# Excess products formed and clipped a cycle ahead, and halves of units placed by head around the score tiles

## The edit

Both excess products of cycle x + 1 are formed in cycle x: that of slot 0 in banks 4 and 5, by head, around the fourth score tile, that of slot 1 behind the fourth tile in banks 0 and 1. ScalarE clips both after the eight exponentials of cycle x, and GpSimd cuts them there in the causal layer. Both bases are formed in the row part: slot 0 by head around the first tile, slot 1 by head around the second. `base`, `excess` and `tops` take the second head first and signal each head by itself. The tiles have two orders now: level (heads alternate from the first product to the last) and staggered (the first head runs ahead by one product, with a half of a unit in the free place at either end). VectorE takes the maxima of both units at the start of its cycle, before its additions. The openings of the layers form the two excess products of cycle 0.

```diff
+
+    def unit_in(self, x, slot):
+
+        found = [(m, u) for sl, m, u in self.units_in(x) if sl == slot]
+        return found[0] if found else None
+
+    def topped(self, m, u, heads):
+
+        return self.NTOP * m + self.tops_to[u] + heads * len(self.units[u])
...
-                def scores(n, p, k, two, free=None):
+                def score(p, k, two, m, h2):
 
                     c, tiles = L.steps[k]
-                    j, q0, diag = tiles[two]
-                    keys = slice(j * P, (j + 1) * P)
-                    queries = slice(c * CH + q0, (c + 1) * CH)
-                    factors = ((Kh[p], Qh[p]), (Kh[p], Ql[p]), (Kl[p], Qh[p]), (auxK, auxQ[p]))
-
-                    def part(m, h2):
-                        kk, qq = factors[m]
-                        return mm(ps[:, 2 * two + h2, q0:CH], kk[head(h2), keys], qq[head(h2), queries], m == 0, m == 3)
+                    j, q0, _ = tiles[two]
+                    kk, qq = ((Kh[p], Qh[p]), (Kh[p], Ql[p]), (Kl[p], Qh[p]), (auxK, auxQ[p]))[m]
+                    ins = mm(ps[:, 2 * two + h2, q0:CH], kk[head(h2), j * P:(j + 1) * P],
+                             qq[head(h2), c * CH + q0:(c + 1) * CH], m == 0, m == 3)
+                    if m == 3:
+                        ins.then_inc(s["st_ready"], 1)
+
+                def scores_level(p, k, two, free=None):
 
                     if free is not None:
                         pe.wait_ge(s["p_ready"], 2 * free - 1)
-                    part(0, 0)
-                    part(1, 0)
+                    score(p, k, two, 0, 0)
                     if free is not None:
                         pe.wait_ge(s["p_ready"], 2 * free)
-                    part(0, 1)
-                    part(2, 0)
-                    part(1, 1)
-                    part(3, 0).then_inc(s["st_ready"], 1)
-                    part(2, 1)
-                    part(3, 1).then_inc(s["st_ready"], 1)
+                    score(p, k, two, 0, 1)
+                    for m in range(1, 4):
+                        score(p, k, two, m, 0)
+                        score(p, k, two, m, 1)
+
+                def scores_staggered(p, k, two, free=None, second=None, first=None):
+
+                    if free is not None:
+                        pe.wait_ge(s["p_ready"], 2 * free - 1)
+                    score(p, k, two, 0, 0)
+                    if second is not None:
+                        second()
+                    score(p, k, two, 1, 0)
+                    if free is not None:
+                        pe.wait_ge(s["p_ready"], 2 * free)
+                    score(p, k, two, 0, 1)
+                    score(p, k, two, 2, 0)
+                    score(p, k, two, 1, 1)
+                    score(p, k, two, 3, 0)
+                    score(p, k, two, 2, 1)
+                    if first is not None:
+                        first()
+                    score(p, k, two, 3, 1)
 
...
+                def excess(h, p, u, b0, heads=(1, 0)):
 
                     for _, t, col, b, nb, _, ends in L.units[u]:
-                        pe.wait_ge(s["hi_ready"], 8 * h + L.qk_needed(t))
-                        pe.wait_ge(s["kd_ready"], NC * h + L.k_needed(t))
+                        if 1 in heads:
+                            pe.wait_ge(s["hi_ready"], 8 * h + L.qk_needed(t))
+                            pe.wait_ge(s["kd_ready"], NC * h + L.k_needed(t))
                         w = nb * P
                         masked = L.featured and b == 0
-                        for h2 in range(2):
+                        for h2 in heads:
                             ins = mm(ps[:, b0 + h2, col:col + w], Qh[p][head(h2), t * P:(t + 1) * P],
                                      Kd[p][head(h2), b * P:b * P + w], True, not masked)
                         if masked:
-                            for h2 in range(2):
+                            for h2 in heads:
                                 ins = mm(ps[:, b0 + h2, col:col + P], auxQ[p][head(h2), t * P:(t + 1) * P],
                                          mk0[head(h2), :], False, True)
-                    ins.then_inc(s["md_ready"], 1)
-
-                def base(h, p, u, b0=MAXB):
-                    for _, t, col, b, nb, _, ends in L.units[u]:
+                    if 0 in heads:
+                        ins.then_inc(s["md_ready"], 1)
+
+                def base(h, p, u, b0=MAXB, heads=(1, 0)):
+                    for seg in L.units[u]:
+                        _, t, col, b, nb, _, ends = seg
                         masked = L.featured and t == 0
                         tiles = Kh[p][:].rearrange("p (b two k) -> p b two k", two=2, k=P)
-                        for h2 in range(2):
+                        for h2 in heads:
                             ins = mm(ps[:, b0 + h2, col:col + nb * P], Qh[p][head(h2), t * P:(t + 1) * P],
                                      tiles[head(h2), b:b + nb, L.base, :], True, not masked)
-                        if masked:
-                            for h2 in range(2):
-                                ins = mm(ps[:, b0 + h2, col:col + nb * P], selq[head(h2), :], negb[head(h2), 0:nb * P], False, True)
-                    ins.then_inc(s["mb_ready"], 1)
+                            if masked:
+                                ins = mm(ps[:, b0 + h2, col:col + nb * P], selq[head(h2), :], negb[head(h2), 0:nb * P],
+                                         False, True)
+                            if seg is L.units[u][-1]:
+                                ins.then_inc(s["mb_ready"], 1)
 
...
+                def excess_ahead(x, slot, heads=(1, 0)):
+
+                    m, u = L.unit_in(x, slot)
+                    excess(m, m % 2, u, SCA if slot else MAXB, heads)
+
...
-                    units = {sl: (m, u) for sl, m, u in L.units_in(x)}
+                    unit0, unit1 = L.unit_in(x, 0), L.unit_in(x, 1)
+                    ahead0, ahead1 = L.unit_in(x + 1, 0), L.unit_in(x + 1, 1)
+                    last = unit1 or unit0
+                    zeroth = L.tile0_in(x)
                     c = L.steps[2 * g][0]
-                    if 0 in units:
-                        m, u = units[0]
-                        at_least(pe, s["top_ready"], L.NTOP * m + L.tops_to[u])
-                        excess(m, m % 2, u, MAXB)
                     if g == 0:
                         pe.wait_ge(s["lo_ready"], 8 * n + 8)
                         if L.featured:
...
                     at_least(pe, s["p_ready"], 2 * (tiles - 1))
-                    for sl, m, u in L.units_in(x - 1):
-                        if sl:
-                            pe.wait_ge(s["relu_ready"], L.NR * m + L.relus_to[u] + 1)
-                    scores(n, p, 2 * g, 0)
+                    for unit in (unit0, unit1):
+                        if unit:
+                            pe.wait_ge(s["relu_ready"], L.NR * unit[0] + L.relus_to[unit[1]] + 1)
+
+                    def base0_second():
+                        base(unit0[0], unit0[0] % 2, unit0[1], heads=(1,))
+
+                    def base0_first():
+                        base(unit0[0], unit0[0] % 2, unit0[1], heads=(0,))
+
+                    def base1_second():
+                        pe.wait_ge(s["top_ready"], L.topped(*unit0, 1))
+                        base(unit1[0], unit1[0] % 2, unit1[1], heads=(1,))
+
+                    def base1_first():
+                        pe.wait_ge(s["top_ready"], L.topped(*unit0, 2))
+                        base(unit1[0], unit1[0] % 2, unit1[1], heads=(0,))
+
+                    def excess0_second():
+                        if last:
+                            pe.wait_ge(s["top_ready"], L.topped(*last, 1))
+                        excess_ahead(x + 1, 0, (1,))
+
+                    def excess0_first():
+                        if last:
+                            pe.wait_ge(s["top_ready"], L.topped(*last, 2))
+                        excess_ahead(x + 1, 0, (0,))
+
+                    if unit0:
+                        scores_staggered(p, 2 * g, 0, None, base0_second, base0_first)
+                    else:
+                        scores_level(p, 2 * g, 0)
                     at_least(pe, s["p_ready"], 2 * (tiles))
                     for b in SLOT_BANK[1:]:
                         if job_at[b] is not None:
                             released(*job_at[b])
                             job_at[b] = None
-                    scores(n, p, 2 * g, 1)
-                    if 0 in units:
-                        m, u = units[0]
-                        pe.wait_ge(s["relu_ready"], L.NR * m + L.relus_to[u] + 1)
-                        base(m, m % 2, u)
-                    scores(n, p, 2 * g + 1, 0, tiles + 1)
-                    scores(n, p, 2 * g + 1, 1, tiles + 2)
-                    if 1 in units:
-                        m, u = units[1]
-                        m0 = L.tile0_in(x)
-                        if m0 is not None:
-                            pe.wait_ge(s["bias_in"], 64 * m0 + 64)
```

(104 more changed lines are left out.)

## The computation

```python
dots = jnp.einsum('bhid,bhjd->bhij', q, k) * scale      # 2048 x 2048 for each head
dots = jnp.where(mask, dots, neg)                       # layers 1 (causal) and 3 (regions)
attn = jax.nn.softmax(dots + bias, axis=-1)             # needs each row's maximum
out = jnp.einsum('bhij,bhjd->bhid', attn, v)
```

## Baseline

| what | value |
|---|---|
| time, median of 3 runs | 3768.78 us (3767.33 to 3770.49) |
| span of the profiled execution | 3767.7 us |
| TensorE matmul (PE) busy | 3593.2 us, 95% of the span |
| VectorE (DVE) busy | 2840.2 us, 75% |
| ScalarE (ACT) busy | 2347.5 us, 62% |
| GpSimd (POOL) busy | 472.3 us, 13% |
| layer 0, 500 to 700 us: PE, DVE, ACT busy | 199.26, 160.00, 133.28 us of 200 |
| causal layer, 1700 to 1900 us: PE, DVE, ACT busy | 193.65, 147.79, 128.86 us of 200 |
| granted TensorE clock in both stretches | 1.00 |
| chain that ended last | PE 87%, DVE 6%, ACT 2% |
| clips of excess products on ScalarE | 321 into `over`, 318 into `wexp` |

### Its profile

One profiled execution on the slowest core, in us unless ns is written; L12 is line 12 of the kernel. 1 busy time (PEld: TensorE's weight loads), 2 busy tenths in 40 slices (PEclk: granted clock), 3 DMA queues, 4 the chain that ended last, 5 costly groups with the idle time before them and its releaser, 6 DMA issues.

```text
span 3767.7 us, 66449 instructions
## 1 busy us (share of the span) xinstructions
PE 3593.2 (95%) x24697; PEld 2099.3 (56%) x24697; DVE 2840.2 (75%) x5643; ACT 2347.5 (62%) x4045; POOL 472.3 (13%) x518
## 2 busy tenths in 40 slices
PE   5999999999999977999999997899999999999999
PEld 3555555555555544565566554355555555555655
DVE  6777878878787766777777777577777877878785
ACT  4666666666666635666666653566666666666664
POOL 2000000000000012323322321000000000001000
PEclk9999999999999988999999997899999999999999
DMA  1000000000000000000000000000000000000000
GB/s 49 8 9 11 10 9 10 9 8 13 7 8 10 13 8 3 16 16 13 16 11 16 14 13 6 20 8 9 8 13 7 10 12 8 9 8 11 7 10 15
DMA packets 43641, 43.14 MB, mean 11 GB/s; under 512 B 16210, under 2 KB 30298, under 8 KB 43066
## 3 DMA queue, kind: packets, MB, share of 16 engines
q1 hardware_dynamic: 43322, 38.88, 3.5%
HBM read 36.38 MB, written 1.69 MB: 10 GB/s over the span
## 4 chain that ended last, share of the span: by engine, by line
PE 87%; DVE 6%; ACT 2%; issue 2%; SPq 1%; POOL 1%; DMA 1%; DVEq 0%; POOLq 0%
PE ps L601 83%; DVE over L1416 1%; PE ps L888 1%; PE ps L949 1%; DVE wexp L1416 1%; PE ps L960 1%; SPq L516 1%; DMA auxQ<-mrow 1%; DVE V L1324 0%; DVE stats L1312 0%; DVE acc L1393 0%; PE ps L986 0%; ACT over L1121 0%; ACT wexp L1121 0%; SPq L472 0%
## 5 line engine op out<-in xcount | busy, mean ns | idle before, releaser
L1393 DVE TENSOR_TENSOR acc<-acc,work 128x1024 f32<-128x1024 f32 (+2 forms) x1152 | 1384.0, 1201 | 62.8 <-ACT work L1106 18.5
L601 PE MATMUL ps<-work,V 128*64 128x512 f32 (+3 forms) x5376 | 1232.9, 579 | 0.0
L601 PE MATMUL ps<-Qh,Kh 64*128 64x512 f32 (+3 forms) x2688 | 864.6, 482 | 22.8 <-DMA auxQ<-mrow 9.6
L1103 ACT ACTIVATE work<-ps 128x512 f32<-128x512 f32 (+1 forms) x1344 | 791.5, 589 | 90.0 <-PE ps L601 85.7
L1416 DVE CUSTOM_DVE_ANT_0 over<-ps,over,mpart 128x512 f32<-128x512 f32 (+3 forms) x642 | 423.3, 697 | 501.5 <-PE ps L601 493.4
L1106 ACT ACTIVATE work<-ps 128x512 f32<-128x512 f32 (+1 forms) x1344 | 797.8, 594 | 0.0
L601 PEld LDWEIGHTS ps<-work,V 128*64 128x64 f32 x5376 | 448.4, 137 | 542.0 <-issue 444.5
L601 PE MATMUL ps<-Qh,Kl 64*128 64x512 f32 (+3 forms) x2688 | 734.0, 387 | 0.0
L601 PE MATMUL ps<-Ql,Kh 64*128 64x512 f32 (+3 forms) x2688 | 728.8, 383 | 0.0
L601 PE MATMUL ps<-auxQ,auxK 64*128 64x512 bf16 (+3 forms) x2688 | 722.3, 380 | 0.0
L1088 ACT ACTIVATE over<-ps 128x1024 f32<-128x1024 f32 (+1 forms) x321 | 315.9, 984 | 575.5 <-PE ps L601 575.5
(11 more groups left out here) (197 smaller groups left out, 2921.9 us busy)
## 6 DMA issues: line engine op xcount, KB each, us to landing
rden<-inverse_sums SPq DMA_DIRECT2D x186, 128.0 KB, 2.9
auxQ<-mrow SPq DMA_DIRECT2D x384, 1.0 KB
wqk<-in_wqk SPq DMA_DIRECT2D x24, 128.0 KB, 2.5
dcomp<-rden SPq DMA_DIRECT2D x186, 2.0 KB
wv<-in_wv SPq DMA_DIRECT2D x24, 64.0 KB, 2.3
inverse_sums<-rcomp SPq DMA_DIRECT2D x93, 4.0 KB, 1.3
work<-in_mlp_w SPq DMA_DIRECT2D x1, 1024.0 KB
work<-in_c_aux SPq DMA_DIRECT2D x1, 1024.0 KB, 4.9
```

The source lines that it names most:

```text
L601: return pe.matmul(o, w, m, start=start, stop=stop, skip_group_check=True)
L1103: act.activation(work[:, 2 * e, q0:CH], ps[:, b, q0:CH], ACT.Exp, scale=L.scale)\
L1393: dve.tensor_tensor(o, o, work[:, slots[two]:slots[two] + 2, q0:CH], ALU.add).then_inc(s["acc_ready"], 1)
```

## Forecast, written ahead of the run

TensorE was taken to bound the kernel, with matmul packing the gain to be had. The terms -70 - 15 + 30 + 14 made -41 us, so 3728 us, 8 times in 10 between 3680 and 3780.

## On the chip

Change in run time: +4.4%.

The kernel takes 3936.86 us after the change (median of 4 runs, 3936.58 to 3938.83), beside 3769.6 us before in the same comparison: 1.0445 times the time before, 95% interval 1.043 to 1.0459. The forecast was 3728 us, the range 3680 to 3780.

What follows compares the result with a forecast made beforehand.

Steps and rivals of the forecast that it cites:

- TensorE is the bound, 99.6% busy, so packing is what can be had: Ordinary layer 0 stretch: TensorE busy 99.6%, VectorE 80%, ScalarE 67%; only tighter packing of matmuls can gain time.
- The heads run one place apart, one place of 0.23 us goes in each of 303 cycles, 70 us: Cycles with units: alternating heads throughout removes the place lost to the stagger, 0.23 us in about 303 cycles, 70 us gained.
- 15 of the 29.6 us of waits on the maxima go, those ahead of the excess: TensorE's waits on row maxima, mostly ahead of the excess: forming it later in the row saves perhaps 15 of 29.6 us.
- The second unit's base comes 0.1 us late, 30 us back: Row start: first maximum ends about 1.4 us in, second unit's base wants its bank at 1.3; 30 us lost.
- The strongest way to the other side: VectorE lags and the bases wait, 3804 us: VectorE takes four maxima before additions; bases wait 0.35 us a cycle instead of 0.1, 3804 us; slower overall given 0.17.
- The rows of maxima have less to hide behind, 14 us: Layers 0 and 3: rows of maxima lose 0.33 us of excess as cover at 64 places, about 45 showing it, 14 us lost.

## Afterwards

### Why the prediction was wrong

A gain of 41 us was forecast, and the kernel lost 167. In what follows a row is the part of a cycle with the four score tiles; the column part behind it has the values products and slots for jobs such as projections. Two units of maxima are formed in it, each from an excess product and a base product, and the second unit's base goes to the PSUM banks that VectorE must have read for the first unit's maxima.

**The main cause.** The change made the second unit's base wait for VectorE's first maximum at a point where VectorE could not be: 1.3 us into each cycle instead of after the fourth tile, 4.2 us in. With that base moved one score tile later and the next excess behind the tiles, and nothing else, the kernel took 3816.6 us instead of 3936.9, so these places make 120 of the 167 us that the change cost. VectorE's own lateness hardly changed: in the cycles where it hurts most it was free 2.5 to 2.6 us into the row both before and after.

**"TensorE is the bound, 99.6% busy, so packing is what can be had."** The first half held and the second was too narrow. VectorE was read by its mean share, 80%, and that hid its worst cycles: behind a projection in the first job slot it is busy with 3.45 us of additions that run 2.6 us into the next row. The kernel before happened to want it 2.8 us in, so it had at most 0.2 us of slack there, not 20%. In those two cycles of each head pair the rows of the two layers without causal mask grew by 59.5 us.

**"The heads run one place apart, one place of 0.23 us goes in each of 303 cycles, 70 us."** This term was mis-sized. The row lasted about 5.2 us before, and 5.30 us after in the ordinary cycles of layer 0. With the base moved, and in another way with the maxima cut to 128 columns, it lasted 5.10 and 5.11 us. So about 0.1 us of the 0.23 is there, and only once the base does not wait; over the 208 rows other than those of cycles 0, 2 and 6 of the two layers without causal mask it was 19.7 us. The place was counted from the order of the program. In the row of the kernel before that starts at 503.32, the two heads start each product of the first two tiles within 0.01 us of each other (the rows at 701.93 and 702.17 of a like cycle count two matmuls each), and the second head slips by 0.18 us only at the third tile; with the base moved later there is such a slip, of 0.17 us, at the fourth tile. That these slips are where the rest of the place went was not tried.

**"15 of the 29.6 us of waits on the maxima go, those ahead of the excess."** Ahead of the excess (`Kd,Qh`) they did go, 12 us of them, and came back several times over ahead of the bases (`Kh,Qh`). Before, then after:

```profile
L601 PE MATMUL ps<-Kd,Qh 64*128 64x512 f32 (+3 forms) x1504 | 351.4, 436 | 28.4 <-DVE mpart L1416 25.3
L601 PE MATMUL ps<-Kh,Qh 64*128 64x512 f32 (+3 forms) x1520 | 439.7, 508 | 19.2 <-DVE mpart L1416 4.3
...
L610 PE MATMUL ps<-Kd,Qh 64*128 64x512 f32 (+2 forms) x1504 | 536.4, 496 | 15.9 <-DVE mpart L1476 13.3
L610 PE MATMUL ps<-Kh,Qh 64*128 64x512 f32 (+3 forms) x1520 | 684.5, 485 | 106.8 <-DVE mcol L1476 67.7
```

In all, the wait of 29.6 us became 38.6, and its companion on the other tile of maxima rose from 9.6 to 74.3 us. The wait stands at whatever takes the bank that VectorE has not read yet, and that was now something earlier in the row.

**"The second unit's base comes 0.1 us late, 30 us back."** The mechanism was right and was named with its place; the size was not. In an ordinary cycle the base came 0.22 us late and the matmul behind it another 0.11 us; what the row lost by it is 0.2 us, as the runs without the wait show. In the cycles behind a first-slot projection it came 2.1 us late in most head pairs. Applying an ordinary cycle's figure to all of them was the step that failed: the term was put at 30 us, and moving the base (with the excess behind it) gave back 120.

**"The strongest way to the other side: VectorE lags and the bases wait, 3804 us."** This is what happened, and the 76 us that it was priced at over the forecast were far too little. The reason that was given for it, four maxima ahead of the additions, is not what the runs bear out as the main thing: with that order kept and the base moved, 120 us went. Putting the second unit's maxima back behind the additions was not tried. Part of the lateness is ScalarE's: it clips both units (1.06 and 1.07 us) before it copies the projection, so VectorE, which had the second unit's maxima to fill that time before, stood idle 1.82 us. With the copy first, and the base where the change has it, the kernel took 3895.5 us, 41 us less.

**"The rows of maxima have less to hide behind, 14 us."** Right in mechanism, too small. The columns ahead of the rows that need them grew by 37.2 us. At a pair's start some 0.9 us of that is a wait that had stood inside the row, behind its excess, and moved: in layer 0, 1.26 - 0.91 = 0.35 us is new there, about the excess of 0.33 us. At the three other places it is mostly 0.3 us, and 0.8 to 1.2 us at seven of them in the last two head pairs. That makes some 24 us in all (an estimate from these distances), and 60 of the 62 places in the cycles of the two layers showed it, not 45.

**The first row of each layer.** The very first row of layers 0 and 3 also grew, by 3.2 and 2.0 us; no run tells why.

**What was not seen at all: the clock.** After the change the granted clock fell to 0.5 (1.2 GHz) for 19 stretches within the three layers, 68 us in all, beside one of 3.4 us before (leaving out one of 13.7 us at the start of the last layer, which both have). Several stand right at a stall, as at 645.9, just behind the base that had waited to 645.11:

```profile
646.36 0.62 PE L610 MATMUL ps<-Qh,Kh 64*128 64x512 f32 x1
```

A score matmul takes 0.62 us there and 0.39 us inside a tile at the full clock. Rows of cycle 6 with the fall last 8.6 us, those without it 7.05, so a fall of 3.4 us costs 1.5 us, and all of them some 28 us (an estimate from these rows). In layer 0 the falls go with the stalls: six of its 12 stalls of about 2 us are followed by one, and with the base moved, or with the copy first, it has none. In the causal layer eight falls stay with the base moved, with the copy first as well or not. The Trainium skill, "TensorE: Matmul & The Clock Gate", What's actually happening, has it that throttling is the array's default and activity lifts it; the falls to 0.5 behind stalls in this trace agree with that.

**What stays.** With the base later, the copy before the clips and the rows of maxima a cycle earlier, the kernel took 3779.1 us against 3768.7, 0.27% more. The early rows of maxima are an addition that the kernel before did not have; without them it is 3794.2 us, 0.67% more. In the layers without causal mask it is ahead a little with all three (the two layers take 2545 us, 2555 before), and the causal layer is 19 us behind (818 us, 799 before). There a projection in the last slot of the column part seems to do what the first slot did elsewhere. From the trace of the changed kernel, in a row that starts at 1794.19:

```profile
1795.03 0.75 DVE L1397 SCALAR_TENSOR_TENSOR Kl<-ps,bqk,Kh 128x512 fp32r<-128x512 f32 x1 [2.89 <-ACT Kh L1127]
...
1796.83 0.48 DVE L1476 CUSTOM_DVE_ANT_0 over<-ps,over,mpart 128x256 f32<-128x256 f32 x1
...
1797.37 0.32 PE L610 MATMUL ps<-Kh,Qh 64*128 64x128 f32 x1 [0.98 <-DVE mcol L1476]
```

The later base took the causal rows from 65 to 31 us above before, and neither of the other two edits took off more than 0.4; that the last slot is the cause of the rest is only read from the trace, and was not tried.

### What to carry to other kernels

When a change makes a saturated engine wait for another one earlier in its cycle, ask where that other engine stands at that very point in its worst cycle, and not what its mean share is: here 80% busy meant at most 0.2 us of slack. Line up the same cycle of every kind (with each job, in each slot) before a figure from an ordinary one is multiplied by their number. And where matmuls overlap, measure from start to start: a busy share of 97% (500 to 700 us of the changed kernel) hid 0.2 us in every ordinary row.

### What the hardware showed that was not expected

- Where TensorE starts again after a wait, and at the start of a row, the first matmul of 512 columns lasts 0.49 us instead of 0.39, and the next pair starts 0.34 us behind it instead of 0.23, 0.11 us more (735.73 to 736.07, 737.22 to 737.56). The first head's matmul at 737.23, which was not late itself, is slowed as well.
- Of 12 stalls of TensorE of about 2 us in layer 0, once or twice in a head pair, six were followed by 3.4 us at half clock, 1.5 us of time each; the six others were not, and of 12 such stalls in layer 3 only one was.
